# Second normalised rows turned for the gate by a load in quarters and 32x32 blocks on VectorE, instead of by TensorE

## The edit

For batches 0 to 29, TensorE no longer turns xn2. The SyncE queue loads the xn2 rows back from DRAM in four quarters, so that partition 32a + l holds columns 128a to 128a + 127 of the tokens l, l + 32, and so on; VectorE then transposes 32x32 blocks, in four instructions of 128x256, straight into the place of x2. The rows of the gate's weights are reordered on the host to suit. ScalarE's two copies go. The gate moves on TensorE from before the second half of the last batch's attention to after `score(g + 2)`, its sum to behind the first half of an output projection, and both use the bank `attn_ps` instead of `bank_a`. The last two batches keep TensorE's transposes, from rows that VectorE normalises once more in the new column order.

```diff
+        quarters = sb("quarters", [P, TILES * GROUPS, P])
+        ordered = quarters.rearrange("p (t g) c -> p t (g c)", t=TILES)
...
         def gate_bank(b):
-            return bank_a if b < LAST else last_banks[2]
+            return attn_ps if b < LAST else last_banks[2]
... SyncE
+                def quarters_x2(b):
+                    sp.wait_ge(xn2_stored, 16 * (b + 1))
+                    need(sp, x2t_ready, b * TILES)
+                    settle(sp)
+                    for a in range(GROUPS):
+                        sp.dma_start(quarters[a * DK:(a + 1) * DK, :, :], xn2_quarters[b, a]).then_inc(x2_quartered, 16)
...
-                for g in range(0, BATCH * DC, 2):
-                    move(g)
+                for n in range(BATCH):
+                    if has(n - 2):
+                        quarters_x2(n - 2)
+                    move(n * DC)
+                    move(n * DC + 2)
... ScalarE, step
                     if heads:
                         exponents(h + 1)
-                    if late:
-                        x2t_out(n - 2, 0)
                     if tail:
                         turned_out(g - 1, 1)
                     if heads:
                         exponents(h + 2)
-                    if late:
-                        x2t_out(n - 2, 1)
...
-                    if late:
-                        gate_out(n - 2)
                     if tail:
                         attn_hi(g - 2)
...
+                    if late:
+                        gate_out(n - 2)
                     if n == 0:
                         weights_hi(3)
... VectorE
                 def normalise_x2(b):
-                    dve.wait_ge(ln2_rstd, b + 1)
+                    dve.wait_ge(ln2_rstd, b + (1 if b < LAST else TILES))
                     need(dve, xn2_stored, b * 16)
-                    need(dve, x2t_full, b * TILES)
                     normalise(1, x2, xn2, xn2_ready)
+                def turn_x2(b):
+                    dve.wait_ge(x2_quartered, 16 * GROUPS * (b + 1))
+                    dve.wait_ge(x2_stored, 16 * (b + 1))
+                    for c in range(DC):
+                        last = nc.vector.transpose(x2t[:, c, :].rearrange("p (g l) -> p g l", l=DK),
+                                                   quarters[:, :, c * DK:(c + 1) * DK])
+                        if c % 2:
+                            last.then_inc(x2t_ready, 1)
... VectorE, step
-                    if late:
-                        logits_out(n - 2)
                     if tail:
                         attn_lo(g - 2)
                         attn_lo(g - 1)
...
                     if heads:
                         invert(g * HPC + HPC + 3)
+                    if late:
+                        turn_x2(n - 2)
                     if heads:
                         scores(g + 2)
                     if proj and n >= 0:
                         x_lo(n + 1, 1)
+                    if late:
+                        logits_out(n - 2)
...
+                    if n == LAST:
+                        for t in range(TILES):
+                            normalise_ordered(n - 1, t)
... TensorE, step
-                    if late:
-                        x2_turn(n - 2, 0)
...
-                    if late:
-                        x2_turn(n - 2, 1)
...
-                    if late:
-                        gate(n - 2)
...
-                    if late:
-                        gate_sum(n - 2)
...
                     if heads:
                         score(g + 2)
+                    if late:
+                        gate(n - 2)
                     if proj and n >= 0:
                         x_turn(n + 1, 1)
                     for t in range(TILES):
                         for half in range(HALVES):
                             if tail:
                                 outputs(n - 1, t, half)
+                            if late and t == 0 and half == 0:
+                                gate_sum(n - 2)
                             if heads:
                                 probs_turn(g + 1, t * HALVES + half)
```

More of the change, by code:

```diff
@@ L75, in attention_block @@
     out_rows = out[0:TOKENS, :].rearrange("(b t p) d -> b p t d", t=TILES, p=P)
+    xn2_quarters = xn2_rows[0:TOKENS, :].rearrange("(b g l) (a c) -> b a l g c", g=GROUPS * TILES, l=DK, a=GROUPS)
     xn2_out = xn2_rows[0:TOKENS, :].rearrange("(b t p) d -> b p t d", t=TILES, p=P)
@@ L219, in attention_block @@
         xn2_stored = sem("xn2_stored")
+        x2_quartered = sem("x2_quartered")
+        ordered_ready = sem("ordered_ready")
         x2t_full = sem("x2t_full")
@@ L482, in x2t_out @@
                     if t == 0:
[L483 to L488, removed]
+                        act.wait_ge(turned, BATCH * DC // 2 * GROUPS)
+                    act.wait_ge(x2t_full, (b - LAST + 1) * TILES + t + 1)
                     nc.scalar.copy(turned_of(b)[:, :, t * P:(t + 1) * P], x2_bank(b, t)[:, :].rearrange(
@@ L492, in xn2_store @@
                 def xn2_store(b):
-                    act.wait_ge(xn2_ready, b + (1 if b < LAST else TILES))
+                    act.wait_ge(xn2_ready, b + 1)
                     settle(act)
@@ L651, in drain @@
                     x2t_out(LAST, 0)
-                    xn2_store(LAST)
                     x2t_out(LAST, 1)
@@ L655, in drain @@
                     gate_out(LAST)
+                    xn2_store(LAST)
                     fall_exponents(LAST)
@@ L689, in normalise_x2, with normalise_ordered @@
                 def normalise_x2(b):
-                    dve.wait_ge(ln2_rstd, b + 1)
+                    dve.wait_ge(ln2_rstd, b + (1 if b < LAST else TILES))
                     need(dve, xn2_stored, b * 16)
-                    need(dve, x2t_full, b * TILES)
                     normalise(1, x2, xn2, xn2_ready)
+                def normalise_ordered(b, t):
+                    dve.wait_ge(ln2_rstd, b + 1 + (t if b == LAST else 0))
+                    if b == LAST:
+                        dve.wait_ge(x2t_full, TILES)
+                    nc.vector.tensor_scalar(
+                        ordered[:, t, :].rearrange("p (c a l) -> p c a l", c=DC, l=DK),
+                        x2[:, t, :].rearrange("p (a c l) -> p c a l", c=DC, l=DK), moments[:, 1, t, 0:1],
+                        rstd[:, 1, t:t + 1], ALU.subtract, ALU.mult).then_inc(ordered_ready, 1)
+                def turn_x2(b):
[6 more added lines that the diff above has]
+                            last.then_inc(x2t_ready, 1)
                 def moments_x(b):
@@ L958, in last_moments @@
                     nc.vector.bn_aggr(moments[:, 1, t, :], stats[:, 1, t, :]).then_inc(ln2_var, 1)
[L960 to L966, removed]
                 def drain():
@@ L977, in drain @@
                         last_moments(t)
-                    last_normalise(0)
+                    normalise_ordered(LAST, 0)
                     logits_out(LAST - 1)
-                    last_normalise(1)
+                    normalise_ordered(LAST, 1)
                     route(LAST - 1)
@@ L983, in drain @@
                     record(LAST - 1)
+                    normalise_x2(LAST)
                     logits_out(LAST)
@@ L1007, in x_turn @@
                     else:
-                        need(pe, logits_copied, b - 2)
+                        need(pe, place_used, b - 3)
                         need(pe, xt_split, b * TILES)
@@ L1013, in x2_turn @@
                 def x2_turn(b, t):
[L1014 to L1025, removed]
+                    pe.wait_ge(ordered_ready, (b - LAST + 1) * TILES + t + 1)
+                    if b < LAST:
+                        if t:
+                            pe.wait_ge(x2t_ready, b * TILES + 1)
+                        else:
+                            pe.wait_ge(place_used, b)
+                    transposed(ordered, t, x2t_full, x2_bank(b, t))
                 def probs_turn(g, r):
@@ L1077, in attend @@
                         pe.wait_ge(v_ready, (b + 1) * TILES)
+                        need(pe, logits_copied, b - 1)
                     for u in range(TILES):
@@ L1154, in gate @@
                     pe.wait_ge(x2t_ready, (b + 1) * TILES)
+                    if b < LAST:
+                        pe.wait_ge(at_split, (b + 2) * DC)
                     for c in range(DC):
@@ L1670, in rows_to_partitions, with rows_to_blocks @@
         return np.ascontiguousarray(np.swapaxes(a, -3, -2))
+    def rows_to_blocks(a):
+        a = a.reshape(a.shape[:-2] + (GROUPS, DC, P // GROUPS, a.shape[-1]))
+        return np.ascontiguousarray(np.swapaxes(a, -3, -2)).reshape(a.shape[:-4] + (P, DC, a.shape[-1]))
     got = {k: np.asarray(a) for k, a in inputs.items()}
@@ L1682 @@
         "b_o": np.ascontiguousarray(np.broadcast_to(got["L0_xattn_bo"], (P, D))),
-        "w_gate": rows_to_partitions(got["L0_ffn_w_gate"], DC),
-        "c_fc": np.ascontiguousarray(got["L0_ffn_c_fc"].reshape(EXPERTS, GROUPS, DC, P // GROUPS, DFF).swapaxes(
-            2, 3).reshape(EXPERTS, P, DC, DFF)),
```

(2 more changed lines are left out.)

## The program it belongs to

```python
x = x + attention(layernorm(x), ctx, ctx, mask, ...)       # x: 32 x 256 x 512, 16 heads of 32
xf = layernorm(x).reshape(8192, 512)                       # "xn2" in the kernel
scores = softmax(xf @ w_gate)                              # w_gate: 512 x 8, the gate
weights, idx = top_k(scores, 2)
...                                                        # each token goes to two of eight experts
x = x + experts(xf, idx, weights)                          # 512 -> 2 x 768 -> 512, capacity 2048
```

## Baseline

| | |
|---|---|
| median of 3 runs | 2890.16 us |
| profiled execution | 2890.72 us, span 2888.9 us |
| attention block | about 0 to 1270 us of the span, experts after it |
| one step (start of the first scores of two steps in a row, 600.38 and 638.47 us) | 38.1 us |
| 600 to 1140 us (540 us): PE busy | 535.86 us, granted clock 1.00 |
| the same, DVE / ACT / POOL busy | 457.66 / 405.15 / 401.70 us |
| the same, DMA engines' busy share | 0.41 |
| store of xn2 to DRAM, median time to landing | 5.1 us, 512 KB each, 32 in all |

### One profiled run, no edit

How to read it: one execution, slowest core, us unless ns; L and a number is a source line. 1 busy time by engine, 2 the same in 40 slices (tenths; PEclk the granted TensorE clock), 3 DMA queues, 4 the chain that set the end, 5 groups by cost and what they waited for, 6 DMA issues and landing times.

```text
span 2888.9 us, 53422 instructions
## 1 busy us (share of the span) xinstructions
PE 2806.9 (97%) x17712; PEld 2300.6 (80%) x17712; DVE 1560.3 (54%) x5032; ACT 1400.7 (48%) x3688; POOL 1264.9 (44%) x1920
## 2 busy tenths in 40 slices
PE   7999999999999999959999999999999999999997
PEld 5888888888888888747888888888888888888886
DVE  5788888888888888853333242333332422423331
ACT  5777777777777777733233232232332322323221
POOL 5677777777777777651121212122222212121211
PEclk9999999999999999969999999999999999999999
DMA  4344443444333344334343434444443434343312
GB/s 146 99 113 112 112 118 110 115 114 116 101 109 113 109 118 114 92 120 120 86 93 85 85 94 81 99 83 91 91 92 81 103 80 102 77 92 91 70 30 29
DMA packets 214728, 280.59 MB, mean 97 GB/s; under 512 B 38464, under 2 KB 126528, under 8 KB 212928
## 3 DMA queue, kind: packets, MB, share of 16 engines
q1 hardware_dynamic: 151392, 143.84, 19.0%
q0 software_dynamic: 32768, 67.26, 13.4%
q10 hardware_dynamic: 30304, 66.07, 6.9%
HBM read 109.53 MB, written 67.90 MB: 61 GB/s over the span
## 4 chain that ended last, share of the span: by engine, by line
PE 54%; DMA 1%; issue 0%; ACT 0%; POOL 0%; DVE 0%; SPq 0%; POOLq 0%
PE a_ps L1630 18%; PE g_ps L1630 18%; PE y_ps L1645 18%; DMA fc_raw<-in_c_fc 1%; DMA out<-y,recs 1%; DMA xg<-xn_rows,lists 0%; POOL xg L1423 0%; DMA lists<-table 0%; ACT fc_hi L1486 0%; POOL out L1471 0%; ACT L1526 0%; ACT y L1542 0%; DVE hidden L1593 0%; ACT act_part L1526 0%; SPq L1365 0%
## 5 line engine op out<-in xcount | busy, mean ns | idle before, releaser
L1471 POOL DMA_INDIRECT out<-y,recs x128 | 204.9, 1600 | 1193.2 <-ACT y L1542 862.0
L406 POOL TENSOR_SCALAR probs<-probs,row_inv 128x256 f32<-128x256 f32 x1024 | 498.7, 502 | 271.7 <-DVE row_inv L742 265.8
L1593 DVE TENSOR_TENSOR hidden<-act_part,g_ps 128x512 f32<-128x512 f32 x192 | 131.9, 687 | 896.9 <-ACT act_part L1526 896.9
L552 ACT ACTIVATE probs<-probs,low 128x256 f32<-128x256 f32 x1024 | 511.0, 502 | 185.2 <-DVE low L733 162.3
L733 DVE CUSTOM_DVE_ANT_0 probs<-scores_ps,mask_add,row_any 128x256 f32<-128x256 f32 x1024 | 429.1, 473 | 28.6 <-PE scores_ps L1097 28.6
L1630 PE MATMUL a_ps<-xe_hi,fc_hi 128*128 128x512 f32 x768 | 300.7, 392 | 5.6 <-DVE hidden L1593 3.0
L1630 PE MATMUL a_ps<-xe_hi,fc_lo 128*128 128x512 f32 x768 | 300.3, 391 | 0.0
L1630 PE MATMUL a_ps<-xe_lo,fc_hi 128*128 128x512 f32 x768 | 300.2, 391 | 0.0
L1645 PE MATMUL y_ps<-pj_hi,ht_hi 128*128 128x512 f32 x768 | 299.6, 390 | 0.7
L1630 PE MATMUL g_ps<-xe_hi,fc_hi 128*128 128x512 f32 x768 | 299.3, 390 | 0.0
L1630 PE MATMUL g_ps<-xe_lo,fc_hi 128*128 128x512 f32 x768 | 299.2, 390 | 0.0
(11 more groups left out here) (204 smaller groups left out, 6522.7 us busy)
## 6 DMA issues: line engine op xcount, KB each, us to landing
probs_m<-blocks SPq DMA_DIRECT2D x1024, 64.0 KB
x_quarters<-xg SPq DMA_DIRECT2D x496, 64.0 KB, 2.0
fc_raw<-in_c_fc SPq DMA_DIRECT2D x24, 1024.0 KB, 5.8
out<-x_xn ACTq DMA_DIRECT2D x32, 512.0 KB, 2.8
xn_rows<-x_xn ACTq DMA_DIRECT2D x32, 512.0 KB, 5.1
cin<-in_ctx_t ACTq DMA_DIRECT2D x31, 512.0 KB, 5.8
xin<-in_x ACTq DMA_DIRECT2D x31, 512.0 KB, 4.3
pj_raw<-in_c_proj SPq DMA_DIRECT2D x8, 1536.0 KB, 6.4
```

Of the source, the lines that this page charges most:

```text
L406: last = nc.gpsimd.tensor_scalar(probs[:, r, t, :], probs[:, r, t, :], row_inv[:, r, t:t + 1], 1.0, ALU.mult, ALU.mult)
L552: last = nc.scalar.activation(probs[:, r, t, :], probs[:, r, t, :], ACT.Exp, scale=-1.0, bias=low[:, r, t:t + 1], accum_out=row_sum[:, r, ...
L1471: nc.gpsimd.indirect_dma_start(out=out[:, :], out_offset=bass.IndirectOffsetOnAxis(ap=recs[:, i * CT + t, 0:1].bitcast(U32), axis=0), in_= ...
L1593: nc.vector.tensor_tensor(hidden[:, m % 2, :], act_part[:, m % 2, :], g_ps[m % 2][:, :], ALU.mult).then_inc(gated, 1)
```

## On the chip

The edit hardly moved the run time (+0.17%).

The changed kernel takes 2894.42 us (median of 40 runs, 2890.49 to 2899.26) against 2890.17 us before (40 runs, 2885.97 to 2893.33). The ratio is 1.0017, with a 95% interval from 1.0012 to 1.0021: 4 us more, clear of noise and under 0.2%. The profiled executions differ by as much, with spans of 2893.3 and 2888.9 us.

A forecast was written before the change was run, and what follows sets the result against it. TensorE was taken to set the attention block's pace until the gate waits for VectorE: 30 x (0.9 - 0.8) + 1, about +4 us, put at +1 us with relief elsewhere. Forecast no change, 2891 us, range 2872 to 2903 us.

The forecast's parts named there:

- Eight transposes less a step: Attention block, TensorE: two groups of four transposes at about 0.4 us go, 0.8 us a step, 24 us over 30 steps.
- TensorE stands for about 0.9 us: At the gate each step: TensorE's scores end near 619.6 us, VectorE's blocks at 620.5; the wait eats the 0.8 us.
- The estimate for the blocks: VectorE before the gate: its four new half-size transposes take 1.4 us, from four of 128x512 in 2.49 us.
- the 1.5 us that VectorE comes earlier: VectorE reaches the blocks at about 619.1 instead of 620.59 us, through two dropped ScalarE copies and an earlier x transpose.
- the reload isn't on the path: Store and reload of the rows: store issued at step start, lands in 5.1 us, leaves some 5 us for the reload.
- VectorE's idle 0.84 us: VectorE before its next scores: standing 0.84 us pays for part of its new work, so nothing else is pushed back.
- 0.1 us a step: Attention steps: 0.9 us of stall less 0.8 us gained, over 30 steps, plus 1 us: about +4 us at worst centre.
- the shading: ScalarE's and TensorE's relief at other waits was to bring the sum from about +4 us to +1 us.
- The drain: End of the attention block: it gains about 1 us of VectorE work.
- half of the stall: Gate wait: half the stall would give 2877 us; no stall at all, 2867 us.

## Afterwards

### Why the prediction was right, and what it sized wrong

The prediction was no change, 2891 us, and the kernel took 2894.42 us against 2890.17 before.

**The main cause.** The dropped transposes were worth their time, and a new wait of TensorE spent it. In each step TensorE came to the gate 1.0 us before VectorE had turned the rows (28.5 us in 29 waits over the attention block; none there before). With the gate moved one place later on TensorE and nothing else but its sum and ScalarE's copy moved with it, the wait was gone and the kernel took 2868.37 us; with three of VectorE's four block transposes left out and the gate where the change put it, 2868.16 us. Both are 26 us under the changed kernel.

- *Eight transposes less a step are worth 0.8 us, 24 us in all, while TensorE is the limit.* Nearly right for a step, too high for the sum. Left out of the kernel before, with all other work kept, they gave 0.75 us in a settled step, but 16.1 us over 29 steps, because a few early steps got longer (one of 41.04 us stood 2.36 us for VectorE), and 17.6 us in all.
- *TensorE reaches the gate 1.7 us earlier in the step, VectorE gets to the blocks 1.5 us earlier, the blocks take 1.4 us, and so TensorE stands for about 0.9 us.* This carried the prediction and held. Measured from the first scores of one step, the scores before the gate started at 18.18 us where they had started at 19.87, 1.69 earlier; VectorE's reciprocal came at 18.72 instead of 20.21, 1.49 earlier; the blocks took 1.42 us, the wait 0.95. The estimate for the blocks came from four transposes of 128x512 in 2.49 us, halved with some allowance. For the 1.5 us that VectorE comes earlier rows gave only ScalarE's two copies, 1.15 us; that it came to 1.49 has luck in it.
- *The store goes out at the start of a step, lands in 5.1 us and leaves 5 us for the reload, so the reload isn't on the path.* Right in the outcome: with the reload left out a step took 38.27 us instead of 38.34. The times were others. In the step that starts at 603.14 us the store was issued at 606.65 and landed 6.5 us later (5.4 in the median of all), SyncE issued the reload from 613.25 on, and VectorE took the rows up at 621.94.
- *VectorE's idle 0.84 us pays for part of the new work, so nothing is pushed back.* Its wait before those scores is gone from the trace, and the times between the other scores of a step did not grow.
- *0.1 us a step and 1 us at the end make +4 us, which relief at other waits brings down to +1.* The first half was right and the shading wrong. A step grew by 0.17 us, so 4.95 us over 29 steps. The one relief seen, the wait of 0.2 us a step for ScalarE, did not pay for it. The relief was an opinion without a row.
- *The drain, what follows the last batch's scores, gains 1 us of VectorE's work.* Missed in place and size. From the last scores to the experts' first transpose nothing was lost (-0.34 us in one profile of each), but the last step up to those scores took 31.76 us instead of 29.00.
- *With half of the stall, 2877 us.* The working gives about 2880 us: 30 x (0.45 - 0.8) + 1 is -9.5 us.

That the total came out at +4, the sum before the shading, is in part luck. The steps, their start and the last step cost 8.2 us together; the experts' block, which the prediction left alone, took 3.5 us less in the profile of after. With other kernels and the same code of the experts it took 1595.9 to 1598.1 us, so this is no gain of the change that the traces show. 3.1 of the 3.5 us lie before the experts' first output matmul.

The last step shows what a second wait can do. The stretches from 16 to 20 and from 20 to 24 us after its first scores, in the changed kernel and then in the one with the gate one place later (window, its length, the busy us of PE, PEld, DVE, ACT and POOL, granted clock, DMA share, GB/s):

```profile
1232.29:1236.29 4.00, 3.06 (x24) 1.45 (x24) 3.31 (x13) 1.41 (x6) 3.97 (x9) 0.50 0.45 110
1236.29:1240.29 4.00, 4.00 (x17) 3.42 (x14) 2.39 (x13) 1.36 (x5) 1.34 (x3) 0.50 0.25 61
```

```profile
1208.29:1212.29 4.00, 4.00 (x21) 2.88 (x22) 3.30 (x13) 1.65 (x7) 3.98 (x9) 0.50 0.32 74
1212.29:1216.29 4.00, 4.00 (x30) 2.77 (x28) 2.60 (x16) 2.80 (x10) 1.38 (x4) 0.93 0.39 97
```

The granted clock in all stretches of 4 us around them, for five kernels; in the first, TensorE waits for masked scores:

| kernel | wait for masked scores | 12 to 16 us | 16 to 20 | 20 to 24 | 24 to 28 | wait at the gate | last step |
|---|---|---|---|---|---|---|---|
| before | 3.20 us | 1.00 | 0.76 | 0.81 | 1.00 | none | 29.00 us |
| changed | 4.07 us | 0.75 | 0.50 | 0.50 | 0.97 | 0.94 us | 31.76 us |
| changed, no reload | 4.07 us | 0.87 | 0.50 | 0.50 | 0.85 | 0.94 us | 32.18 us |
| changed, gate one place later | 4.07 us | 0.72 | 0.50 | 0.93 | 1.00 | none | 29.67 us |
| changed, one block of four | 4.07 us | 0.79 | 0.50 | 0.86 | 1.00 | none | 29.78 us |

So the wait at the gate did not bring the clock down to 0.50, the lower of its two levels (1.2 GHz): after the wait of 4.07 us it fell so far without it too. With the wait at the gate it stayed there through one more stretch, and the last step was 2.0 to 2.5 us longer, of which the wait is 0.94. This is one profile of each kernel, and that the one causes the other is not shown.

The Trainium skill, "PSUM — Partial Sum Buffer", section "Engine vs sequencer instructions", says that matmuls start and complete in program order. The trace agrees: TensorE had the x transpose and 1.5 us of output projection ready to run behind the gate, and stood at it 0.95 us all the same; with the gate written one place later it went on. The Trainium skill, "VectorE: DVE Perf Modes", section "The three transpose paths", lists VectorE's blocks at 311 ns and TensorE's transpose at 390 ns for 128x128 in bf16 and says that VectorE turns only within 32x32 blocks. By that the two look alike. Here, in float32 and in a running stream, four transposes held TensorE 0.36 to 0.44 us, and VectorE took 1.42 us for twice as many elements; what decided was how the end of VectorE's 1.42 us fell against the moment when TensorE asked for the rows.

### What to carry to other kernels

When work moves from the engine that sets the pace to a helper, write down for one step when the consumer will now come to the result and when the helper will have it, both shifted by all that the change takes from their lists. Here the two came 1.0 us apart, and that ate the 0.8 us gained. An instruction that has slack should stand in the busy engine's order a little behind the place where its input is just ready: moving the gate behind 1.9 us of other work turned +4 us into -21 us.

### What the runs showed of the hardware that was not expected

- Leaving out the reload, 128 KB four times a step, changed a step by 0.06 us but the start of the next block by 6.3 us (10.08 us instead of 3.75 before GpSimd's first instruction), and the kernel became 5 us slower. The gate reads zeros in that kernel, so the tokens are routed otherwise too; the cause is open.
- VectorE's four 32x32-block transposes of 128x256 read the loaded rows and write with strides in 1.42 us, 0.36 us each, against 0.62 us for one of 128x512 (2.49 us for four): a little over half the time for half the elements.
- With an idle gap at the gate in every step, TensorE's granted clock stayed at 1.00 from 600 to 1140 us; in the last step it fell to 0.50, behind a gap of 4.07 us, and it fell as far with the gate one place later, where no gap at the gate followed.
